# Attention block: weight and x loads requested in the middle of a step

## The edit

The n-th pass of SyncE's loop now waits first for the scores of unit `n+2`, then issues the loads of that pass, and only then waits for that unit's transposed blocks and saves them. All four parts of x are issued in pass 1, and the weights of head 3 move from pass 1 to pass 2. Before the loop the first load of head 2's weights goes ahead of the saves of units 1 and 2 and waits for an earlier result; ScalarE and VectorE make the first y ahead of the split of weights 1.

```diff
+        sp_turn = sem("sp_turn")
...
             save_blocks(0)
-            for n in (1, 2):
-                sp.wait_ge(blocks_ready, TILES * (n + 1))
-                save_blocks(n)
...
+            load_weights(2, FIRST.count(("q", 0, 1)))
+            for n in (1, 2):
+                sp.wait_ge(blocks_ready, TILES * (n + 1))
+                save_blocks(n)
...
-                if not last:
-                    sp.wait_ge(y_ready, CC * (b + 1))
-                    load_x(0)
-                    load_x(1)
...
                     if n + AHEAD < UNITS or not last:
-                        sp.wait_ge(blocks_ready, TILES * UNITS * b + TILES * (n + AHEAD + 1))
-                        save_blocks(n + AHEAD)
+                        sp.wait_ge(scores_ready, TILES * UNITS * b + TILES * (n + AHEAD + 1))
+                        sp.sem_inc(sp_turn, 1)
                     if n == 1 and not last:
-                        load_x(2)
-                        load_x(3)
-                    if n == 1:
+                        sp.wait_ge(y_ready, CC * (b + 1))
+                        for c in range(CC):
+                            load_x(c)
+                    if n == 2:
                         load_weights(3, place.count(("vt", 1, 1)))
                     if n in (3, 5) and not last:
                         load_weights((n + 5) // 2, place.count(("vt", (n + 1) // 2, 1)))
                     if n == 7 and not last:
                         load_weights(2, place.count(("vt", NEXT, 1)))
+                    if n + AHEAD < UNITS or not last:
+                        sp.wait_ge(blocks_ready, TILES * UNITS * b + TILES * (n + AHEAD + 1))
+                        save_blocks(n + AHEAD)
...
-            load_weights(2, START_N)
...
             weights(0)
-            weights(1)
             for c in range(CC):
                 y_part(0, c)
-            for i in range(2, HEADS + 1):
+            for i in range(1, HEADS + 1):
                 weights(i)
...
             weights(0)
-            weights(1)
             for c in range(CC):
                 y_part(0, c)
+            weights(1)
             weights(2)
```

More of the change, by code:

```diff
@@ L299, in _ @@
             save_blocks(0)
-            for n in (1, 2):
-                sp.wait_ge(blocks_ready, TILES * (n + 1))
-                save_blocks(n)
-            sp.wait_ge(w_saved, 4 * DMA_DONE)
-            sp.wait_ge(w_loaded[0], DMA_DONE)
-            sp.wait_ge(w_loaded[1], DMA_DONE)
             def load_weights(h, free_at):
@@ L311, in load_weights @@
                              ).then_inc(w_loaded[h % 2], DMA_DONE)
+            sp.wait_ge(w_saved, 4 * DMA_DONE)
+            sp.wait_ge(w_loaded[0], DMA_DONE)
+            sp.wait_ge(w_loaded[1], DMA_DONE)
+            load_weights(2, FIRST.count(("q", 0, 1)))
+            for n in (1, 2):
+                sp.wait_ge(blocks_ready, TILES * (n + 1))
+                save_blocks(n)
             def batch(b, last):
```

## The computation

```python
y = (x - mean) / sqrt(var + 1e-5) * gn_weight + gn_bias      # mean, var over one whole batch
q, k, v = split((y.reshape(b, c, s).T) @ qkv_w.T + qkv_b)    # b 16, c 512, s 1024; 4 heads
attn = softmax(q @ k.T / sqrt(128))
o = (attn @ v) @ out_w.T + out_b
return x + o                                                 # all float32
```

## Baseline

| | |
|---|---|
| median of 3 runs | 3161.84 us (3160.06 to 3174.36) |
| the profiled execution | 3158.57 us, span 3156.8 us |
| granted TensorE clock | 0.979 |
| TensorE busy | 2947.6 us (93%) |
| VectorE, GpSimd, ScalarE busy | 2015.6, 1902.5, 1472.3 us |
| DRAM traffic | 747.99 MB, mean 237 GB/s |
| turned<-squares_dram, issue to landing | 256 loads of 1024 KB, median 10.2 us |
| w_now<-w_split_dram, issue to landing | 62 loads of 1536 KB, median 13.2 us |

### Profiler output for the unedited kernel

The page is one execution under the profiler, slowest core; times in us unless marked ns, Lnnn a source line. Parts: engine busy times, 40 slices in busy tenths (PEclk is TensorE's granted clock), DMA queues, the critical chain, the costliest instruction groups (busy, mean ns, idle before and its releaser), DMA issues.

```text
span 3156.8 us, 40264 instructions
## 1 busy us (share of the span) xinstructions
PE 2947.6 (93%) x12864; PEld 2388.4 (76%) x12864; DVE 2015.6 (64%) x2581; ACT 1472.3 (47%) x2126; POOL 1902.5 (60%) x1130
## 2 busy tenths in 40 slices
PE   5899899898999999999999999989989999998996
PEld 4678787787877878878777777878778787787875
DVE  6575766657666575766657667576665756666562
ACT  4354544535445454544535445444454544535352
POOL 4565656656666475665657557565665756646564
PEclk9899999999999999999999999999999999999998
DMA  6768767677777767868677686776777778686765
GB/s 235 236 208 247 254 216 257 224 233 256 227 259 228 247 217 246 282 194 276 210 235 269 214 281 212 244 256 224 248 238 238 235 237 268 208 278 204 240 227 171
DMA packets 265782, 747.99 MB, mean 237 GB/s; under 512 B 18720, under 2 KB 18720, under 8 KB 257312
## 3 DMA queue, kind: packets, MB, share of 16 engines
q1 hardware_dynamic: 130320, 477.16, 48.2%
q10 hardware_dynamic: 135312, 268.46, 24.9%
HBM read 437.27 MB, written 308.28 MB: 236 GB/s over the span
## 4 chain that ended last, share of the span: by engine, by line
PE 54%; DMA 23%; issue 8%; DVE 6%; POOL 5%; ACT 2%; SPq 1%; ACTq 1%; DVEq 0%; POOLq 0%
PE ring L770 27%; DMA turned<-squares_dram 20%; PE attended L770 13%; PE bank L770 13%; POOL turned L397 4%; DVE y_lo L607 2%; DVE neg_max L612 1%; DMA squares_dram<-blocks 1%; DVE blocks L620 1%; ACT turned_hi L482 1%; DMA out_dram<-rows 1%; DVE bn L579 1%; POOL probs L391 1%; SPq L293 1%; ACT y_hi L461 1%
## 5 line engine op out<-in xcount | busy, mean ns | idle before, releaser
L397 POOL TENSOR_TENSOR turned<-turned,turned_hi 128x1024 fp32r<-128x1024 f32 x512 | 1229.8, 2431 | 107.7 <-ACT turned_hi L482 106.8
L391 POOL TENSOR_SCALAR probs<-probs,row_scale 128x1024 f32<-128x1024 f32 x512 | 576.6, 1128 | 1101.0 <-DVE row_scale L616 1100.5
L476 ACT ACTIVATE probs<-bank,neg_max 128x1024 f32<-128x1024 f32 x512 | 572.3, 1118 | 1081.5 <-DVE neg_max L612 1053.4
L770 PE MATMUL ring<-y_hi,w_now 128*128 128x512 f32 x3072 | 974.7, 392 | 19.3 <-DVE y_lo L607 9.1
L612 DVE TENSOR_REDUCE neg_max<-bank 128x1 f32<-128x1024 f32 x512 | 609.8, 1216 | 202.5 <-PE bank L770 191.7
L770 PEld LDWEIGHTS ring<-y_hi,w_now 128*128 128x128 f32 x3072 | 580.4, 189 | 146.0 <-issue 14.8
L482 ACT ACTIVATE turned_hi<-turned 128x1024 fp32r<-128x1024 f32 x512 | 519.7, 1052 | 360.3 <-DMA turned<-squares_dram 360.2
L620 DVE STREAM_TRANSPOSE blocks<-probs 128x1024 f32<-128x1024 f32 x512 | 632.2, 1236 | 77.7 <-DMA squares_dram<-blocks 65.1
L770 PE MATMUL ring<-y_lo,w_now 128*128 128x512 f32 x1536 | 600.2, 391 | 0.0
L770 PE MATMUL bank<-k_hi,q_hi 128*128 128x512 f32 x1024 | 422.8, 413 | 85.4 <-ACT probs L476 72.5
L770 PE MATMUL attended<-turned_hi,v_hi 128*128 128x512 f32 x1024 | 414.4, 405 | 85.4 <-POOL turned L397 84.9
(11 more groups left out here) (57 smaller groups left out, 2602.7 us busy)
## 6 DMA issues: line engine op xcount, KB each, us to landing
squares_dram<-blocks SPq DMA_DIRECT2D x512, 512.0 KB, 8.1
turned<-squares_dram ACTq DMA_DIRECT2D x256, 1024.0 KB, 10.2
w_now<-w_split_dram SPq DMA_DIRECT2D x62, 1536.0 KB, 13.2
x_in<-x_dram SPq DMA_DIRECT2D x64, 512.0 KB, 8.0
rows<-x_dram SPq DMA_DIRECT2D x128, 256.0 KB, 5.6
out_dram<-rows SPq DMA_DIRECT2D x128, 256.0 KB, 8.9
w_split_dram<-w_now SPq DMA_DIRECT2D x2, 1536.0 KB, 8.9
blocks<-w_qkv_dram SPq DMA_DIRECT2D x2, 768.0 KB, 8.2
```

The source lines that it names most:

```text
L391: pool.tensor_scalar(probs[:, t, :], probs[:, t, :], row_scale[:, t:t + 1], 1.0, ALU.mult, ALU.mult).then_inc(probs_ready, 1)
L397: pool.tensor_tensor(turned[:, :, pair, :], turned[:, :, pair, :].bitcast(F32), turned_hi[:, :, pair, :].bitcast(F32), ALU.subtract).then_ ...
L476: act.activation(probs[:, t, :], scores_of(t), ACT.Exp, bias=neg_max[:, t:t + 1], accum_out=row_sum[:, t:t + 1]).then_inc(exp_ready, 1)
L770: done = nc.tensor.matmul(psum, left, right, start=(m == 0), stop=(m == final))
```

## Forecast, written ahead of the run

TensorE was taken to bound the kernel, with about 209 us idle to win back. Gains of 30 us (y step) and 6 us (first weights) less 10 us (new waits) made 26 us: 3136 us, range 3105 to 3168.

## Timing with the edit

The kernel now needs 2.7% more time.

The changed kernel takes 3252.97 us (median; 3247.26 to 3260.78) where the kernel before took 3168.1 us beside it: a ratio of 1.0269, 95% interval 1.0227 to 1.0311. It is slower by 2.7%. I had forecast 3136 us.

A forecast was written before the change was run, and what follows sets the result against it.

The forecast's parts named there:

- What bounds the kernel: Whole kernel: TensorE bounds it, busy 2947.6 of 3156.8 us; better timed transfers could give back at most about 209 us.
- The y step gives back about 2 us a batch: Step making the next batch's y: with weight loads moved out, about 2 us back in each of 15 batches, 30 us.
- The first weight load, 6 us: Outside the loop: the first weight load comes earlier and its 7.0 us wait nearly goes, a gain of 6 us.
- y ahead of the second weight split gives nothing: Before the loop: y ahead of weights(1) gains nothing, as the first y already follows its normalisation.
- 0.7 us a batch lost in the steps that take the weights: Steps taking the moved weights: new waits for low parts cost 0.7 us a batch, 10 us in all.
- The way to the other side: Weight loads and x slow their own step's second turned load; five steps lose 1 us each, 75 us: 3200 us; slower 0.15.

## Looking back

### Why the prediction was wrong

A batch is eight steps of the loop. In a step ScalarE takes the high part of each piece of turned blocks, and in an odd step it also splits k and q, from which VectorE makes k_lo and q_lo for TensorE.

The main cause of the loss: two weight loads a batch now go out in steps 3 and 7, about 3 us behind that step's second load of turned blocks, and this load lands 2.6 and 5.1 us later (10.05 to 12.62 us, 9.68 to 14.73 us). ScalarE's program has the second k split and the q split behind the high part that waits for this load, so TensorE waits 106.0 us for q_lo and k_lo (13.1 us before), and the two steps grow by 4.2 and 4.5 us in each batch. With those two loads alone moved to the same place in the old kernel, it took 3256.84 us against 3169.36; with those two alone put back, the changed kernel took 3155.21 us; with every transfer left as changed and ScalarE's splits taken ahead of the high parts, it took 3109.39 us.

- **What bounds the kernel: right.** I put the limit at TensorE and its idle time of 209 us. The loss is 58.0 us more of that idle time, and 30.5 us in matmuls that ran longer, at a lower clock (below).
- **The y step gives back about 2 us a batch: right.** I expected the weight load to leave the step that makes the next batch's y, and 30 us from that. The load of turned blocks there fell from 14.66 to 9.66 us, and the step after it, in which the wait for the exponentials falls, went from 27.63 to 26.01 us: 1.6 us, over 15 batches 24 us. With the two weight loads put back that step took 27.60 us again.
- **The first weight load, 6 us: right.** The 7.0 us wait for it is gone; the first step of the loop went from 28.18 to 19.76 us, 8.4 us less.
- **y ahead of the second weight split gives nothing: right.** The loop's first step begins at 99.18 us in one trace and at 99.35 us in the other.
- **0.7 us a batch lost in the steps that take the weights: the step that failed.** I saw that the weights would go out some 3 us behind the second load of turned blocks, and priced what follows on one path only: high part, GpSimd's low part, attended values. The path that broke is another one: the second k split and the q split follow the same high part in ScalarE's program. The two steps lost 4.2 + 4.5 = 8.7 us a batch, 130 us over 15 batches, twelve times the term. Less the 24 and 8 us gained that makes 98 us, and the span grew by 88.5 us, as most other steps fell a little. The trace before had it: in step 3 ScalarE took high part 2 at 1319.58 us, only when the load had landed, and k and q behind it at 1320.55 and 1322.07 us; TensorE already waited 0.5 us a batch there for q_lo. A load that lands later had no slack on that path.
- **The way to the other side: right in kind, wrong in path and shape.** I had five steps losing 1 us each, 3200 us, with every weight load and x as culprits, on the path from the second load to attended values. Two steps lost over 4 us each. Step 1, with all of x, moved by 0.2 us; step 2, where the load lands no later than before (13.23 and 13.39 us), moved by -0.3 us; step 5 gets its weights 12.6 us into the step, when the second turned load is nearly in (landing 5.49 and 5.44 us).
- **The clock added half as much again.** I gave each new wait its own length only. In steps 3 and 7 TensorE's idle time grew by 2.9 and 3.0 us a batch, and the steps by 4.2 and 4.5 us. The wait of 2.99 us for q_lo shows where the rest comes from, in the stretches around it (core 0: us of each, busy us and instructions of each engine, granted clock, DMA share, GB/s), in the changed kernel:

```profile
1347.90:1350.90 3.00, 0.02 (x1) 0.00 (x1) 2.67 (x4) 1.82 (x3) 3.00 (x2) 1.00 0.50 175
1350.90:1355.40 4.50, 4.49 (x13) 3.55 (x14) 2.28 (x3) 1.20 (x2) 4.20 (x5) 0.63 0.90 246
1355.40:1364.00 8.60, 8.60 (x44) 7.21 (x43) 5.77 (x9) 4.27 (x8) 2.60 (x3) 1.00 0.97 240
```

The clock is 0.63 of full in the second, so most of it at the lower level of 1.2 GHz, and 1.00 in the third. The chain of waits shows 4.52 us for these 12 score matmuls; in the kernel before, 12 that followed other matmuls at a clock of 1.00 took 2.72 us:

```profile
1350.91 4.52 PE bank L770 x12
```

```profile
1309.70 2.72 PE bank L770 x12
```

A wait of 2.99 us so cost 4.8 us. Some 0.3 us of that is the start after a wait (12 matmuls behind a 2.52 us wait in step 7 of the same batch took 3.04 us at a clock of 1.00), and 1.5 us is the clock. Not every such wait does it: of the 28 waits for q_lo or k_lo in steps 3 and 7 of the changed kernel, the 4.5 us behind it had a mean clock of 0.50 to 0.67 in 24 cases and of 1.00 in four, one of them a wait of 2.93 us. Over the span, a mean clock of 0.979 against 0.969 is by estimate 2 x 0.021 x 3156.8 = 133 us at the lower level before and 2 x 0.031 x 3245.3 = 201 us after; half of the 69 us more is lost, 34 us, if TensorE was busy in them, which agrees with the 30.5 us by which the matmuls' busy time grew. The Trainium skill describes this in "TensorE: Matmul & The Clock Gate", section "HAM oscillation — how this bites in real kernels": waits for transfers between blocks of matmuls let the clock drop, and each next block starts cold. The trace agrees for 24 of these 28 waits, with clocks of 0.50 to 0.67 behind them, and does not for the other four.

On the collision itself: the weights are issued by SyncE and the turned blocks by ScalarE, and the one still delays the other, by up to 5.1 us. The Trainium skill says in "DMA: Bandwidth & Descriptors", section "Issuing engines are not separate DMA queues", that transfers started by different engines run on the same 16 DMA engines and interleave. The landing times of steps 3 and 7 agree: 12.62 and 14.73 us with the two weight loads in the middle of the step, 9.97 and 10.95 us with them put back.

### What to carry to other kernels

Before a transfer is moved in time, look at the load that it will now meet, and then at everything that stands behind that load's consumer in the same engine's program, not only at what the consumer feeds. Work of an in-order engine that is ready should stand ahead of work that waits for a transfer: with that order the same moved loads made this kernel 2.1% faster than before (interval 1.5 to 2.6%), and with the old one 2.7% slower. The order has a price, as the high parts then come later: without the moved loads it gained 0.35% only, and one step grew from 20.77 to 22.47 us. A better median landing time (10.2 to 9.6 us here) says nothing as long as the two loads that have no slack got later.

### What I had not expected of the hardware

A wait of about 3 us on TensorE mostly cost well over its length, and not always: the 2.99 us wait was followed by 12 matmuls in 4.52 us in place of 2.72 us, while behind a wait of 2.93 us elsewhere the clock was 1.00. A third of the 88.5 us of loss (30.5 us) came as slower matmuls and not as idle time. And 3.4 to 5.0 us off the second turned load in three even steps were worth about 2 us to a batch, 1.6 us of it in the step behind the y step, while 2.6 and 5.1 us more in two odd steps cost 8.7 us.
